# A mixture of experts whose first weights are halved tile by tile in its own stage

## The diff under test

The first product's weights make no round trip any more. In the self-attention only the second product's pieces stay (8 of 24), and the five lists of steps are made anew for it. In the experts' stage each tile loads the float32 weights of its expert's first product whole (the same 1408 KB) into a buffer of its own, three tiles deep, and ScalarE and VectorE split them there, in three parts per tile (512, 512 and 384 columns of both blocks of rows), at fixed places between their other work, up to two tiles ahead (`SPLITS`). The loads of the first product are issued one tile earlier in the queue's order than those of the second. The clearing of `he` goes from VectorE to GpSimd.

```diff
-PIECES = DC + 1
...
+STAGES = 3
+W1_PARTS = [slice(4 * P * u, min(4 * P * u + 4 * P, WP)) for u in range(UN)]
+PIECES = [(i, u) for i in range(NT) for u in range(UN)]
+SPLITS = {}
+for i in range(NT):
+    for u in range(UN):
+        at = UN + sum(len(s) for s in SPLITS.values())
+        SPLITS[i, u] = [q for q in PIECES[at:at + (COUNT[i] if i else 2)] if q[0] < i + WB]
...
-SELF_PE = steps("ZS0 ZS1 ZS2 ZW0 ZS3 ZS4 ZW1 ZS5 ZW2 ZS6 ZW3 X0 X1 ZW4 ZS7 V0 V1 ZW5 ZS8 Q0 Q1 ZS9 ZW6 ZS10 ZW7 ZW8 V2 "
...
+SELF_PE = steps("ZS0 ZS1 ZS2 ZS3 X0 ZW0 ZW1 X1 ZS4 ZS5 ZW2 K0 ZW3 ZS6 K1 ZW4 Q0 Q1 ZS7 V0 ZS8 V1 ZW5 ZS9 ZW6 V2 ZS10 "
...
-                 "CU9 XU11 HI20 CU10 CU11 AC13 AC14 AC15 HI21 XU12 HI22 CU12 XU13 XU14 XU15 CU13 CU14 CU15 HI23")
...
+                 "AC13 AC14 XU8 XU9 XU10 XU11 AC15 CU4 CU5 CU6 CU7 XU12 XU13 CU8 CU9 XU14 CU10 XU15 CU11 CU12 CU13 CU14 "
+                 "CU15")
...
-        wsp = nc.dram_tensor("wsp", (E, PIECES, P, 2, WP), F16).ap()
+        wsp = nc.dram_tensor("wsp", (E, P, 2, WP), F16).ap()
...
-                        e, k, j = q // PIECES, q % PIECES, q % 2
+                        j = q % 2
                         after(sp, w_low, q - 1)
-                        if k < DC:
-                            sp.dma_start(w_whole[:, j], a["w1T"][e, P * k:P * k + P]).then_inc(w_in[j], 16)
-                        else:
-                            sp.dma_start(w_whole[:, j, 0:(FT - 1) * D].rearrange("p (t d) -> p t d", d=D),
-                                         a["w2T"][e, 0:(FT - 1) * P].rearrange("(t p) d -> p t d", p=P)).then_inc(w_in[j], 16)
-                            sp.dma_start(w_whole[:, j, (FT - 1) * D:WP],
-                                         a["w2T"][e, (FT - 1) * P:F].rearrange("r (h f) -> (r h) f", h=2)).then_inc(w_in[j], 16)
+                        sp.dma_start(w_whole[:, j, 0:(FT - 1) * D].rearrange("p (t d) -> p t d", d=D),
+                                     a["w2T"][q, 0:(FT - 1) * P].rearrange("(t p) d -> p t d", p=P)).then_inc(w_in[j], 16)
+                        sp.dma_start(w_whole[:, j, (FT - 1) * D:WP],
+                                     a["w2T"][q, (FT - 1) * P:F].rearrange("r (h f) -> (r h) f", h=2)).then_inc(w_in[j], 16)
...
-                            sp.dma_start(wsp[n // PIECES, n % PIECES], w_parts[:, n % 2]).then_inc(w_out[n % 2], 16)
+                            sp.dma_start(wsp[n], w_parts[:, n % 2]).then_inc(w_out[n % 2], 16)
...
-                            e, k, j = n // PIECES, n % PIECES, n % 2
-                            act.wait_ge(w_in[j], 16 * sum(1 if q % PIECES < DC else 2 for q in range(j, n + 1, 2)))
+                            j = n % 2
+                            act.wait_ge(w_in[j], 32 * (n // 2) + 32)
...
+            w1s = c2.enter_context(nc.sbuf_tensor("w1s", [P, STAGES, DC, WP], F32))
...
-                    def load(i, e):
+                    def expert(i):
+
+                        h = UPTO[i]
+                        return bass.ds(sp.value_load(tei[0:1, h:h + 1], min_val=0, max_val=E - 1), 1)
+
+                    def load_first(i):
+
+                        j = i % STAGES
+                        if i >= STAGES:
+                            sp.wait_ge(w_low, E + UN * (i - STAGES + 1))
+                        sp.dma_start(w1s[:, j], a["w1T"][expert(i)].rearrange("o (c p) f -> p (o c) f", p=P)).then_inc(w1_in[j], 16)
+
+                    def load_second(i):
 
                         j = i % WB
-                        after(sp, ag_done, UN * (i - WB + 1))
-                        sp.dma_start(w1p[:, j].rearrange("p c z f -> p c (z f)"),
-                                     wsp[e, 0:DC].rearrange("o c p z f -> p (o c) (z f)")).then_inc(w1_in[j], 16)
                         after(sp, y_done, i - WB + 1)
-                        whole = wsp[e, DC].rearrange("o p z f -> (o p) z f")
+                        whole = wsp[expert(i)].rearrange("o p z f -> (o p) z f")
                         sp.dma_start(w2p[:, j, :, 0:FT - 1].rearrange("p z t d -> p z (t d)"), whole[:, :, 0:(FT - 1) * D]).then_inc(w2_in[j], 16)
                         for z in range(2):
                             sp.dma_start(w2p[0:FROWS[-1], j, z, FT - 1].rearrange("r (h f) -> r h f", h=2),
                                          whole[:, z, (FT - 1) * D:WP].rearrange("(r h) f -> r h f", h=2)).then_inc(w2_in[j], 16)
 
+                    sp.wait_ge(te_ready, 1)
+                    load_first(0)
                     for j in range(2):
-                        sp.wait_ge(w_out[j], 16 * (E * PIECES // 2))
-                    sp.wait_ge(te_ready, 1)
+                        sp.wait_ge(w_out[j], 16 * (E // 2))
                     for i in range(NT):
-                        h = UPTO[i]
-                        e = sp.value_load(tei[0:1, h:h + 1], min_val=0, max_val=E - 1)
-                        load(i, bass.ds(e, 1))
+                        if i + 1 < NT:
+                            load_first(i + 1)
+                        load_second(i)
...
+                    pool.wait_ge(xn_stored, 16 * NCH)
+                    pool.wait_ge(acc_stored, 16 * NCH + 16)
+                    pool.memset(he[:], 0.0).then_inc(he_clear, 1)
                     pool.wait_ge(rows_ready, 1)
-                    pool.wait_ge(xn_stored, 16 * NCH)
                     for i in range(2):
                         gather(i)
-                    pool.wait_ge(acc_stored, 16 * NCH + 16)
...
-                    dve.memset(he[:], 0.0).then_inc(he_clear, 1)
...
+                    def low_w1(i, u):
+
+                        dve.wait_ge(w_high, E + UN * i + u + 1)
+                        j, part = i % STAGES, W1_PARTS[u]
+                        dve.scalar_tensor_tensor(w1p[:, i % WB, :, 1, part], w1s[:, j, :, part], WSCALE, w1p[:, i % WB, :, 0, part], ALU.mult, ALU.subtract).then_inc(w_low, 1)
...
+                    low_w1(0, 0)
                     low_rows(0)
+                    low_w1(0, 1)
+                    low_w1(0, 2)
                     for i in range(NT):
                         gates(i, 0)
                         if i > 0:
                             low_product(i - 1, 2)
+                            for q, n in SPLITS[i - 1, 2]:
+                                low_w1(q, n)
                         gates(i, 1)
                         low_product(i, 0)
                         if i + 1 < NT:
                             low_rows(i + 1)
+                        for q, n in SPLITS[i, 0]:
+                            low_w1(q, n)
                         if i > 0:
                             keep_y(i - 1)
                         gates(i, 2)
                         low_product(i, 1)
+                        for q, n in SPLITS[i, 1]:
+                            low_w1(q, n)
...
+                    def high_w1(i, u):
+
+                        j, part = i % STAGES, W1_PARTS[u]
+                        act.wait_ge(w1_in[j], 16 * (i // STAGES) + 16)
+                        after(act, ag_done, UN * (i - WB) + u + 1)
+                        act.activation(w1p[:, i % WB, :, 0, part], w1s[:, j, :, part], ACT.Copy, scale=WSCALE).then_inc(w_high, 1)
...
+                    high_w1(0, 0)
                     high_rows(0)
+                    high_w1(0, 1)
+                    high_w1(0, 2)
                     for i in range(NT):
                         for u in range(UN):
+                            some = SPLITS[i, u]
                             silu(i, u)
+                            for q, n in some[0:1]:
+                                high_w1(q, n)
                             high_product(i, u)
                             if u == 0 and i + 1 < NT:
                                 high_rows(i + 1)
+                            for q, n in some[1:]:
+                                high_w1(q, n)
...
+                        pe.wait_ge(w_low, E + g + 1)
...
-                        pe.wait_ge(w1_in[i % WB], 16 * (i // WB) + 16)
```

More of the change, by code:

```diff
@@ L137 @@
 HT = TILES // 2
-SELF_PE = steps("ZS0 ZS1 ZS2 ZW0 ZS3 ZS4 ZW1 ZS5 ZW2 ZS6 ZW3 X0 X1 ZW4 ZS7 V0 V1 ZW5 ZS8 Q0 Q1 ZS9 ZW6 ZS10 ZW7 ZW8 V2 "
[7 rows of a table removed]
-SELF_ACT = steps("ZE0 ZE1 ZE2 ZE3 ZE4 XN0 XN1 XN2 XN3 ZE5 XC0 XC1 XN4 ZE6 ZE7 ZE8 QH0 QH1 ZE9 ZE10 ZE11 ZE12 KH0 XN5 "
[6 rows of a table removed]
-SELF_POOL = steps("ZL0 ZL1 ZL2 ZL3 ZL4 BO0 ZL5 ZL6 ZL7 ZL8 ZL9 ZL10 ZL11 ZL12 BO1 ZA0 BO2 HG0 BO3 HW0 PR0 HM0 VG0 VG1 "
-                  "VG2 VG3 HG1 HW1 PR1 HM1 VG4 VG5 VG6 VG7")
-SELF_DVE = steps("ZN0 ST0 ST1 ST2 ST3 ST4 N0 ST5 ST6 ST7 ST8 ST9 ST10 ST11 ST12 ST13 ST14 N1 VV0 HS0 VV1 HS1 QL0 QL1 "
[8 rows of a table removed]
-SELF_SP = steps("RO0 SQ0 WL0 WL1 SK0 RO1 WL2 WS0 WL3 WS1 SQ1 WL4 WS2 SK1 WL5 WS3 SH0 SH1 SQ2 WS4 WL6 WL7 SH2 SH3 WS5 "
[3 rows of a table removed]
+SELF_PE = steps("ZS0 ZS1 ZS2 ZS3 X0 ZW0 ZW1 X1 ZS4 ZS5 ZW2 K0 ZW3 ZS6 K1 ZW4 Q0 Q1 ZS7 V0 ZS8 V1 ZW5 ZS9 ZW6 V2 ZS10 "
[7 rows of a table added]
```

(9 more changed lines are left out.)

## The computation

```python
x = x + _L0_xattn_ref(_layernorm(x), ctx_1024, ctx_1024, mask_BxSxS2_ik1, ...)
x = x + _L0_attn_ref(_layernorm(x), ...)
x = x + _L0_ffn_ref(_layernorm(x), wqkv, w1, w2)     # w1 (8, 1408, 256), w2 (8, 256, 704), float32

# in _L0_ffn_ref: logits (2048, 8) from wqkv, then
top_logits, idx = jax.lax.top_k(logits, 2)
for e in range(8):
    h1 = x_rep @ w1[e].T
    a, g = jnp.split(h1, 2, axis=-1)
    he = jax.nn.silu(a) * g @ w2[e].T
    out = out + jnp.where((expert_ids == e)[:, None], he, 0)
```

## Baseline

| | us |
|---|---|
| time, median of 3 (lowest, highest) | 1885.15 (1883.78, 1885.42) |
| the profiled execution's own time, and its span | 1884.02, 1882.2 |
| busy: TensorE, VectorE, ScalarE, GpSimd | 1736.2, 1387.1, 1307.0, 1293.4 |
| 16 DMA engines, `wsp<-w_parts` | 24 stores of 704 KB, median 5.8 us |
| 16 DMA engines, `w1p<-wsp` | 24 loads of 1408 KB, median 8.0 us |

### Its profile

One profiled execution on the slowest core, in us unless ns is written; L12 is line 12 of the kernel. 1 busy time (PEld: TensorE's weight loads), 2 busy tenths in 40 slices (PEclk: granted clock), 3 DMA queues, 4 the chain that ended last, 5 costly groups with the idle time before them and its releaser, 6 DMA issues. The chain is left out here.

```text
span 1882.2 us, 59167 instructions
## 1 busy us (share of the span) xinstructions
PE 1736.2 (92%) x24673; PEld 1146.0 (61%) x24673; DVE 1387.1 (74%) x3579; ACT 1307.0 (69%) x1610; POOL 1293.4 (69%) x669
## 2 busy tenths in 40 slices
PE   6899999999999999999999999999778993699996
PEld 3566666666666666666666666666534672588885
DVE  7788888888888888888888888788766566544443
ACT  5588788888878888878888878888664442233332
POOL 3488888898888888898898888888652100243442
PEclk9999999999999999999999999999898785799998
DMA  8544445444445544445554545554166674688884
GB/s 274 157 119 121 128 113 156 130 127 112 131 117 151 136 129 112 131 117 146 138 132 111 132 117 142 134 138 104 51 215 203 202 236 148 241 248 254 267 245 119
DMA packets 170923, 290.83 MB, mean 155 GB/s; under 512 B 56162, under 2 KB 138466, under 8 KB 170434
## 3 DMA queue, kind: packets, MB, share of 16 engines
q1 hardware_dynamic: 163170, 276.83, 50.6%
q0 software_dynamic: 7488, 10.23, 2.7%
HBM read 169.80 MB, written 33.16 MB: 108 GB/s over the span
## 5 line engine op out<-in xcount | busy, mean ns | idle before, releaser
L420 POOL TENSOR_TENSOR pl<-pT,ph 128x1024 f16<-128x1024 f32 x416 | 881.7, 2132 | 188.4 <-ACT ph L462 188.2
L679 DVE CUSTOM_DVE_ANT_0 junk<-ring,mbias 128x804 bf16<-128x804 f32 x496 | 491.5, 991 | 155.7 <-issue 150.1
L460 ACT ACTIVATE pT<-score,small 128x1024 f32<-128x1024 f32 (+1 forms) x416 | 464.5, 1117 | 68.0 <-PE score L485 34.0
L462 ACT ACTIVATE ph<-score,small 128x1024 f16<-128x1024 f32 (+1 forms) x416 | 464.5, 1117 | 0.0
L883 PE MATMUL ring<-cp,wkp 128*128 128x402 f16 x1536 | 309.0, 338 | 10.2 <-DVE kst L758 3.3
L894 PE MATMUL ring<-wvp,cp 128*128 128x256 f16 (+1 forms) x2496 | 306.3, 274 | 2.9 <-DVE v L664 1.7
L894 PEld LDWEIGHTS ring<-wvp,cp 128*128 128x128 f16 (+1 forms) x2496 | 233.7, 99 | 78.4 <-issue 21.8
L623 POOL TENSOR_TENSOR cp<-cx,cp 128x804 f16<-128x804 f32 x128 | 252.9, 1996 | 21.5 <-ACT cp L792 21.5
L800 ACT ACTIVATE kh<-ring,small 128x402 f16<-128x402 f32 x256 | 155.2, 606 | 154.9 <-PE ring L883 154.9
L908 PE MATMUL ring<-kh,qm 32*128 32x402 f16 x992 | 253.1, 334 | 4.9 <-DVE mx L679 0.3
L507 PE MATMUL o_acc<-v,pl 128*128 128x33 f16 (+1 forms) x3328 | 240.2, 178 | 0.0
(11 more groups left out here) (243 smaller groups left out, 2098.5 us busy)
## 6 DMA issues: line engine op xcount, KB each, us to landing
cx<-in_ctxT SPq DMA_DIRECT2D x32, 1601.0 KB, 6.7
w1p<-wsp SPq DMA_DIRECT2D x24, 1408.0 KB, 8.0
kst<-kh SPq DMA_DIRECT2D x256, 100.5 KB, 2.9
msk<-in_mask SPq DMA_DIRECT2D x64, 400.2 KB, 5.5
kst<-kh SPq DMA_DIRECT2D x256, 99.6 KB, 2.5
wsp<-w_parts SPq DMA_DIRECT2D x24, 704.0 KB, 5.8
w2p<-wsp SPq DMA_DIRECT2D x24, 640.0 KB, 4.3
kst<-kl SPq DMA_DIRECT2D x128, 100.5 KB, 2.7
```

Of the source, the lines that this page charges most:

```text
L420: pool.tensor_tensor(pl[:, u].rearrange("p h q -> p (h q)"), pT[:, u], ph[:, u].rearrange("p h q -> p (h q)"), ALU.subtract).then_inc(pl_r ...
L460: act.activation(pT[0:n, u].rearrange("k (h a q) -> k a h q", a=2, q=S), scored, ACT.Exp, bias=lift[0:n, 0:1], scale=SSCALE)
L462: act.activation(ph[0:n, u].rearrange("k h (a q) -> k a h q", a=2), scored, ACT.Exp, bias=lift[0:n, 0:1], scale=SSCALE).then_inc(exp_done, 1)
L679: dve.tensor_tensor_reduce(junk[:, n % 2], made[:, :, 0:KW], mbias[:, j, 2 * KW * half:2 * KW * half + 2 * KW].rearrange("p (c k) -> p c k ...
```

## A guess before measuring

The prediction took TensorE to bound the experts' stage (60.77 of 62 us) and its 35 us of idling to cap the self-attention's gain; -14 and +5 us made net -9, 1876 us, 8 in 10 between 1860 and 1894.

## Measured

The edit saved 1.2% of the run time.

The changed kernel takes 1864.95 us (median of 4 runs, 1860.71 to 1868.99) against 1885.26 us: a ratio of 0.9883, 95% interval 0.986 to 0.9907, that is 1.2% or about 22 us faster (the medians differ by 20.3 us). The forecast was 1876 us, in a range of 1860 to 1894.

What follows compares the result with a forecast made beforehand.

Steps and rivals of the forecast that it cites:

- The gain of the self-attention, put at 14 us: Self-attention stage: taking out 16 of 24 pieces saves 14 us, 11 from TensorE's idle time and 3 at the very end.
- the third: Self-attention: TensorE waits for ScalarE and VectorE only in places, so a third of its 35 us of idling is gained, 11 us.
- About 35 us of TensorE idling is all that the stage can give without a faster clock: Self-attention: TensorE is busy 182.65 of 218 us, so at most about 35 us can be gained at the same clock.
- The end of the stage, 3 us: Very end of the self-attention: the last piece, VectorE's 1.62 us and one more of ScalarE, leaves the path, saving 3 us.
- The experts' stage, +5: Experts' stage: 3 us for pieces delaying TensorE and 3 at the start, less 1 for the moved clearing, make +5 us.
- The start, put at 3 us: Start of the experts' stage: the first piece's halving behind the landing, and the second load sharing the queues, add 3 us.
- In full course, put at 3 us for 24 tiles: Experts' 24 tiles: pieces of about 1 us can stand before a gate or half that TensorE needs, adding 3 us in all.
- VectorE to 47, ScalarE to 39 us in 62, and both fit: Experts' stage, six tiles of 62 us: VectorE rises from 27.7 to about 47, ScalarE from 22.8 to 39; both still fit.
- the 3.3 us that the prediction wrote: Experts' stage: halving the first product's weights takes 3.3 us of VectorE in each tile.
- The forecast rival: Experts' stage: ScalarE waiting for loads stalls TensorE 1 us in each of 24 tiles, kernel 1898 us; slower overall given 0.24.

## Afterwards

### Why the prediction was right in its direction and wrong in its size

The main cause of the 22 us: the self-attention was made 28.6 us shorter in the traces (end at 1549.6 instead of 1578.2 us) by taking 16 of 24 weight pieces out of it and ordering its steps anew, and only both together do it; the new experts' stage gave 5 to 9 us back. Kernels that made only one of the two changes show this, all with the new experts' stage; the ratios are to the kernel before. In the second row 14 of the 16 pieces are still halved, but loaded and stored as one row only.

| self-attention | old order | new order |
|---|---|---|
| all 24 pieces | 1.0050 (1.0030 to 1.0071) | 1.0035 to 1.0060, three placements of the pieces |
| 14 pieces without transfers | 1.0044 (1.0022 to 1.0067) | 0.9994 (0.9983 to 1.0005) |
| 8 pieces | 0.9983 (0.9963 to 1.0003) | 0.9883 (0.986 to 0.9907), the change |

- **The gain of the self-attention, put at 14 us: the failed step.** The prediction took the work away and counted a third of TensorE's 35 us of idle time, 11 us, and 3 us at the end of the stage. The stage gave 28.6 us in the traces, and 31 us (1.7%) by the run with the old self-attention in whole beside the new experts' stage. What was left out is that the five lists were remade: with the same work left, the new lists give 1.0%, 18.7 us (0.9983 against 0.9883 and, measured again, 0.9885). The diff showed it, and the prediction gave it no term. It could not have been priced by the order alone either: with all pieces kept the same new order gave 0.15% at best, within the noise, and the pieces then cost 1.5 to 1.8%, 28 to 33 us, where they cost 13 in the old order.
- **That the removal alone gave 14.0 us is luck in the number.** With the 16 pieces struck out of the old lists the kernel took 1884.95 us against 1898.95 us with them (by the ratios 13 us). But the third was a guess, and the 3 us at the end were not in it: the last piece stays in both kernels and still stood behind the last router copy when the others were struck. In the traces of the two, TensorE's idle time up to the end of the self-attention fell by 8.6 us.
- **Why the order needs the room.** Both orders have TensorE do the same matmuls. In the new one the last maximum of the scores begins at 1485.7 us instead of 1526.0, and TensorE's idle time up to the end of the stage falls from 86.9 to 62.5 us. With all pieces put back into the new order that maximum begins at 1507.2 us or later in three placements. ScalarE stood 25.2 or 37.7 us for loads of pieces in two of them and held all behind it: TensorE waited 12.1 us for ScalarE's exponentials (`pT`) in the second, and 0.4 us in the change. The Trainium skill, "TensorE: Matmul & The Clock Gate", in the table of its head, gives ScalarE and VectorE a queue in strict order; the trace agrees, as every step behind the waiting one starts after it. That this wait is the whole of the loss is not shown: without the transfers it is 8.7 us, and the kernel still is 1.1% slower than the change. In the placement with the shorter wait half of the loss in the trace is TensorE's busy time, 19 us more for the same matmuls at a granted clock of 0.75 instead of 0.83 in the stage. Nor were better places for 24 pieces sought than the three tried; a search might find some.
- **"About 35 us of TensorE idling is all that the stage can give without a faster clock": not a bound.** The idle time gave 24.3 us, but TensorE's busy time fell too, by 4.3 us, from 1491.3 to 1487.1 us for the same 22240 matmuls up to the end of the stage, at a granted clock of 0.84 before and 0.83 after from 1360 us on. The Trainium skill, "Perfetto Trace Analysis", section "Identifying the Most-Contended Engine", warns that the busy share of matmuls does not tell how close to its limit TensorE is; the traces agree, as the same matmuls were busy for 1487 to 1506 us, depending on the kernel.
- **The end of the stage, 3 us: about right in size, but not by the removal.** From the last router copy to the experts' first VectorE instruction it was 2.6 us before and is 0.3 us after. The piece that stood there (1.62 us of VectorE) is one of the eight that stay; the new lists moved it forward.
- **The experts' stage, +5: right within what was measured.** The two traces give +5.3 us (304.0 to 309.3); the kernel with the old self-attention in whole and the new experts' stage took 9.4 us more than the kernel before (6 to 13). The same code of the self-attention was 4.5 us longer in that kernel's trace than in that of before (222.5 against 218.0 us, clock 0.80 against 0.84), so single traces split the time no closer than this. The start, put at 3 us, cost 3.3 us by the fourth tile (its last silu starts 83.2 us after the stage began, before 79.9): 2.0 us until the first matmul (1591.07 - 1549.6 against 1617.66 - 1578.2), and 1.3 us behind it, where the first 24 matmuls ran at half the clock and took 1.2 us longer. In full course, put at 3 us for 24 tiles, a round of three tiles takes 31.16 us instead of 30.89, which makes some 2 us.
- **VectorE to 47, ScalarE to 39 us in 62, and both fit: right.** They were 45.80 and 36.78 us, TensorE 60.22 of 62 us. (By its own rows a tile's low halves are 3.5 us of VectorE, not the 3.3 us that the prediction wrote; in the new parts they took 3.3.) The forecast rival, ScalarE stopped by the load of the tile after next in each tile, did not come: from 1600 us on ScalarE waited for such loads 2.9 us in all (first line).

```profile
ACT w1p L1728 <- DMA w1s<-in_w1T: 2.9, 2, 1.6
...
PE ring L1811 <- DVE hep L1643: 8.0, 8, 2.1
```

Both lines are waits of the kernel after from 1600 us to its end. By the second TensorE waits once in each round of three tiles for a low half of the second product's operand, 8.0 us in all. Before it was 6.4 us over the whole stage, so this wait grew by 1.6 us.

### What to carry to other kernels

Where a change takes work out of a stage and also orders the stage anew, give the order a term of its own, and price the two together: here 31 us came of both, 13 us of the removal alone and nothing clear of the noise of the order alone. A freed slot is only worth what the order puts into it. Work with a round trip through two buffers can cost more in a short stage than its instructions: in the tight order the 24 pieces also brought 25 to 38 us of waits for their loads on ScalarE, in the old order 1.2 us. Moving such work to a stage whose side engines idle half of the time (27.7 and 22.8 us busy of 62) cost 5 to 9 us, although TensorE was 98% busy there.

### What the runs showed of the hardware that was not expected

The first product of the experts ran at a granted clock of 0.50 of 2.4 GHz (1.2 GHz) in the kernel after and at 1.00 in the kernel before, though both came out of 38 us in which TensorE was busy for only 6.6 and 6.7 us. The two stretches, before and then after:

```profile
1616.50:1623.00 6.50, 4.29 (x70) 4.13 (x70) 2.45 (x8) 3.77 (x8) 0.94 (x1) 1.00 1.05 389
```

```profile
1588.00:1594.00 6.00, 2.94 (x26) 2.96 (x27) 3.56 (x4) 4.47 (x6) 0.94 (x1) 0.50 1.05 389
```

Before, TensorE worked 3.88 us from 1611.95 us on (matmuls of the sort and two turns), and the granted clock rose while it did: 0.50 until 1615 us, 0.62 in the next microsecond, 1.00 from 1616 us. After, it had as much work from 1582.72 us on (3.95 us), but the clock stayed at 0.50 through it, through the 4.3 us of idling behind it and through the first product, and rose only after 1595 us. So the idling does not explain it: the clock had not risen when it began. In the ten traces with the new experts' stage the first 24 matmuls took 2.72 us each time, in the one trace of the kernel before 1.50 us; why the clock rose before and not after stays open, and with one trace of before it can be chance. The microsecond of the rise before, and the whole of burst, idling and first matmul after:

```profile
1615.00:1616.00 1.00, 0.96 (x9) 0.63 (x7) 0.34 (x3) 0.00 (x0) 0.47 (x1) 0.62 1.01 409
```

```profile
1582.72:1591.07 8.35, 3.95 (x35) 2.91 (x36) 5.24 (x11) 2.75 (x4) 4.13 (x3) 0.50 0.99 376
```

A store of 704 KB of halves landed in 3.6 us (median) in the kernel after, instead of 5.8 us in the kernel before, with the self-attention's traffic at 123 instead of 212 GB/s. The total traffic is not what made it faster: with all 24 pieces in the new order, at 206 to 213 GB/s, a store took 3.9 to 4.0 us, and with all of them in the old order 5.4 us.
